# Feature-interaction tower: far products of two blocks on 128 partitions by 128 columns, placed by DMAs

### What is the reference?

```python
def _cin_layer(h, x0, W, b):
    z = jnp.einsum('bhd,bmd->bhmd', h, x0).reshape(bsz, H * M, d)
    out = jnp.einsum('bcd,oc->bod', z, W) + b[None, :, None]
    return jax.nn.relu(out)
e = jnp.stack([tbl_0[ids[:, 0]], ..., tbl_31[ids[:, 31]]], axis=1)   # 1024 x 32 x 64
out0 = _cin_layer(e, e, W0, b0)              # 128 x 1024 weights
direct0 = out0[:, 64:, :]
direct1 = _cin_layer(out0[:, :64, :], e, W1, b1)   # 128 x 2048 weights
z = jnp.sum(jnp.concatenate([direct0, direct1], axis=1), axis=-1)
h = jnp.maximum(jnp.concatenate([z, dense_ctx], axis=1) @ W_top1 + b_top1, 0.0)
h = jnp.maximum(h @ W_top2 + b_top2, 0.0)
y = h @ W_top3
```

### What does the change do?

The 16 far pairs of two blocks are laid out as 128 partitions (2 blocks x 64, four of them to a pair) by 128 columns, not 32 partitions by 512. GpSimd multiplies them there, ScalarE writes one rounded copy, GpSimd subtracts, and three DMAs on SyncE's queue put the low part once and the rounded part twice into one of two stacks of 98 x 512. The far work for blocks t+2 and t+3 is now placed in the even block t (after GpSimd's second and fourth low part), where it was in the odd block. The two gathers of a block are issued at two places, not one behind the other. ScalarE writes the direct rows of layer 0 of two blocks one below the other (partitions 0 to 63 and 64 to 127), so that VectorE's sum is one of 128x512 in place of 64x1024; two copies at the end bring the sums to where the top network reads them. At the start the loads of layer 1's weights, their rounding and their splitting are moved behind the first blocks' loads and products. TensorE's loop body has four blocks in place of two.

```diff
@@ -77,14 +77,19 @@
         emb = sb("emb", [P, 4, 2 * D])
         feat = sb("feat", [P, 2, RT, N])
         prod0 = sb("prod0", [P, Z0 // 2, 2, N])
-        far_x = sb("far_x", [Q, 2, N])
-        far = sb("far", [Q, N])
-        far_stack = sb("far_stack", [STACK, N], fp32r)
+
+        far_x = sb("far_x", [P, 2, N // 4])
+        far = sb("far", [P, N // 4])
+        far_high = sb("far_high", [P, N // 4], fp32r)
+        far_low = sb("far_low", [P, N // 4], fp32r)
+        far_stack = sb("far_stack", [STACK, 2, N], fp32r)
         prod1 = sb("prod1", [P, 2, N])
         full = sb("full", [P, NPOOL, 2, N])
         high = sb("high", [P, NSP, 2, N], fp32r)
         low = sb("low", [P, NSP, 2, N], fp32r)
-        direct0 = sb("direct0", [P, 4, N])
+
+        direct0 = sb("direct0", [P, 2, N])
+        sums0 = sb("sums0", [P, B // 2])
         direct1 = sb("direct1", [P, 4, N])
         top_a = sb("top_a", [P, B])
         top_b = sb("top_b", [P, B])
@@ -206,8 +213,6 @@
             sp.dma_start(w0r_sb, w0_rev).then_inc(w0_loaded, 16)
             sp.dma_start(w0_far_sb[:, :, :, :], w0_far).then_inc(w0_loaded, 16)
             sp.dma_start(b1_sb[:, :], b1).then_inc(b1_loaded, 16)
-            sp.dma_start(w1_sb, w1).then_inc(w1_loaded, 16)
-            sp.dma_start(w1_plain_sb[:, :, :], w1_plain).then_inc(w1_plain_loaded, 16)
 
 
             def load_features(slot, part):
@@ -226,17 +231,28 @@
 
             def load_far(slot):
 
-                for half in range(2):
-                    src = bass.AP(scratch, (2 * slot * F + half * Q // 2) * N,
-                                  [[N, Q // 2], [2 * F * N, 2], [1, N]])
-                    sp.dma_start(far_x[:, half, :], src).then_inc(far_loaded, 16)
+                for u in range(2):
+                    src = bass.AP(scratch, 2 * (slot + u) * F * N, [[P, P // 2], [Q // 2 * N, 2], [1, P]])
+                    sp.dma_start(far_x[P // 2 * u:P // 2 * u + P // 2, :, :], src).then_inc(far_loaded, 16)
+
+            def move_far(slot):
+
+                stack = far_stack[:, slot // 2, :].bitcast(fp32)
+                sp.dma_start(stack[0:Q, :], far_low[:, :].bitcast(fp32)).then_inc(far_moved, 16)
+                for r in (1, 2):
+                    sp.dma_start(stack[Q * r:Q * r + Q, :], far_high[:, :].bitcast(fp32)).then_inc(far_moved, 16)
 
             sp.wait_ge(x_stored, 32)
             load_features(0, 0)
             load_features(0, 1)
             sp.wait_ge(x_stored, 64)
             load_far(0)
-            for part in range(2, len(LOADS)):
+            load_features(0, 2)
+            sp.dma_start(w1_sb, w1).then_inc(w1_loaded, 16)
+            sp.dma_start(w1_plain_sb[:, :, :], w1_plain).then_inc(w1_plain_loaded, 16)
+            sp.wait_ge(far_split, 2)
+            move_far(0)
+            for part in range(3, len(LOADS)):
                 load_features(0, part)
             for part in range(len(LOADS)):
                 load_features(1, part)
@@ -252,12 +268,16 @@
             def step(t, s):
 
 
+
                 wait(sp, x_stored, 32 * min(t + 4, T) if known(t) else 32 * (t + 4))
                 load_features((s + 2) % 4, 0)
                 if s % 2 == 0:
                     if known(t) and t == 0:
                         sp.wait_ge(far_made, 2)
                     load_far((s + 2) % 4)
+                else:
+                    wait(sp, far_split, t + 3)
+                    move_far((s + 1) % 4)
                 wait_product(sp, t, 4)
                 load_features((s + 2) % 4, 1)
                 wait_product(sp, t, 5)
@@ -287,12 +307,11 @@
                 nc.gpsimd.tensor_tensor(low[:, j, :, :], full[:, BY_POOL.index(i), :, :],
                                         high[:, j, :, :].bitcast(fp32), op=ALU.subtract).then_inc(low_by_pool, 1)
 
-            def gather(slot, rows):
-
-                for u in range(2):
-                    nc.gpsimd.indirect_dma_start(emb[:, slot, u * D:u * D + D], None, table,
-                                                 bass.IndirectOffsetOnAxis(ap=rows[:, u:u + 1], axis=0))\
-                        .then_inc(gathered[slot], 16)
+            def gather(slot, u, rows):
+
+                nc.gpsimd.indirect_dma_start(emb[:, slot, u * D:u * D + D], None, table,
+                                             bass.IndirectOffsetOnAxis(ap=rows[:, u:u + 1], axis=0))\
+                    .then_inc(gathered[slot], 16)
 
             def far_product(t):
 
@@ -300,10 +319,11 @@
                 wait(pool, far_split, t)
                 nc.gpsimd.tensor_tensor(far[:, :], far_x[:, 0, :], far_x[:, 1, :], op=ALU.mult).then_inc(far_made, 2)
 
-            def far_low(t):
+            def far_low_part(t):
                 wait(pool, far_rounded, t + 2)
-                nc.gpsimd.tensor_tensor(far_stack[0:Q, :], far[0:Q, :],
-                                        far_stack[0:Q, :].bitcast(fp32), op=ALU.subtract).then_inc(far_split, 2)
+                wait(pool, far_moved, 24 * t)
+                nc.gpsimd.tensor_tensor(far_low[:, :], far[:, :], far_high[:, :].bitcast(fp32), op=ALU.subtract)\
+                    .then_inc(far_split, 2)
 
             def pick_rows(g, par):
                 nc.gpsimd.tensor_copy(rows_now[:, par, :], rows_sb[:, bass.ds(g * 2 * GROUP, 2 * GROUP)])\
@@ -313,37 +333,36 @@
                 for c in range(GROUP):
                     t = g * GROUP + c
                     more = not (known(t) and t + AHEAD >= T)
-                    far_too = c % 2 == 1 and not (known(t) and t == T - 1)
-                    if far_too:
-                        far_product(t + 1)
+                    far_too = c % 2 == 0 and not (known(t) and t == T - 2)
                     for n, i in enumerate(BY_POOL):
                         if c == 2 and n == 2 and not (known(g) and g == G - 1):
 
                             pick_rows(g + 1, 1 - par)
                             wait(pool, rows_picked, g + 1)
                         low_part(t, i)
-                        if n == 0 and far_too:
-                            far_low(t + 1)
-                        if n == 2 and more:
+                        if n == 1 and far_too:
+                            far_product(t + 2)
+                        if n == 3 and far_too:
+                            far_low_part(t + 2)
+                        if n in (0, 2) and more:
 
                             col = 2 * ((c + AHEAD) % GROUP)
                             if known(t):
                                 rows = rows_sb[:, 2 * (t + AHEAD):2 * (t + AHEAD) + 2]
                             else:
                                 rows = rows_now[:, par if c + AHEAD < GROUP else 1 - par, col:col + 2]
-                            gather((c + AHEAD) % 4, rows)
+                            gather((c + AHEAD) % 4, n // 2, rows)
 
             pool.wait_ge(rows_ready, 1)
-            for t in range(2):
-                gather(t, rows_sb[:, 2 * t:2 * t + 2])
-            nc.gpsimd.memset(far_stack[:, :].bitcast(fp32), 1.0).then_inc(ones_set, 1)
-            for t in range(2, 4):
-                gather(t, rows_sb[:, 2 * t:2 * t + 2])
-            for t in range(4, AHEAD):
-                pool.wait_ge(x_stored, 32 * (t - 3))
-                gather(t - 4, rows_sb[:, 2 * t:2 * t + 2])
+            for t in range(AHEAD):
+                if t >= 4:
+                    pool.wait_ge(x_stored, 32 * (t - 3))
+                for u in range(2):
+                    gather(t % 4, u, rows_sb[:, 2 * t:2 * t + 2])
+                if t == 1:
+                    nc.gpsimd.memset(far_stack[:, :, :].bitcast(fp32), 1.0).then_inc(ones_set, 1)
             far_product(0)
-            far_low(0)
+            far_low_part(0)
             group(0, 0)
             group(1, 1)
             with pool.Fori(1, G // 2 - 1) as pair:
@@ -384,12 +403,9 @@
             def round_far(t):
 
                 wait(act, far_made, t + 2)
-                wait(act, out0_ready, t)
-                if known(t) and t == 0:
-                    act.wait_ge(ones_set, 1)
-                for r in range(3):
-                    last = nc.scalar.activation(far_stack[Q * r:Q * r + Q, :], far[:, :], ACT.Copy)
-                last.then_inc(far_rounded, 2)
+                wait(act, far_split, t)
+                wait(act, far_moved, 24 * t)
+                nc.scalar.activation(far_high[:, :], far[:, :], ACT.Copy).then_inc(far_rounded, 2)
 
             def relu0(t):
                 wait(act, out0_ready, t + 1)
@@ -409,7 +425,8 @@
             def relu0_direct(t, slot):
                 wait(act, out0_ready, t + 1)
                 wait(act, summed0, t - 3)
-                nc.scalar.activation(direct0[HID:P, slot, :], out0[HID:P, :], ACT.Relu).then_inc(direct0_ready, 1)
+                rows = slice(HID * (slot % 2), HID * (slot % 2) + HID)
+                nc.scalar.activation(direct0[rows, slot // 2, :], out0[HID:P, :], ACT.Relu).then_inc(direct0_ready, 1)
 
             def relu1(t, slot):
```

(87 more changed lines are left out.)

### What does the profiler show before the change?

How to read it: one execution, slowest core, us unless ns; L and a number is a source line. 1 busy time by engine, 2 the same in 40 slices (tenths; PEclk the granted TensorE clock), 3 DMA queues, 4 the chain that set the end, 5 groups by cost and what they waited for, 6 DMA issues and landing times.

```text
span 2038.8 us, 32138 instructions
## 1 busy us (share of the span) xinstructions
PE 1987.7 (97%) x7128; PEld 1341.4 (66%) x7128; DVE 1924.7 (94%) x1684; ACT 1674.2 (82%) x2272; POOL 1916.6 (94%) x1036
## 2 busy tenths in 40 slices
PE   4999999999999999999999999999999999999999
PEld 2666666666666666666666666666666666666666
DVE  5999999999999999999999999999999999999994
ACT  4888888888888888888888888888888888888885
POOL 6999999999999999999999999999999999999982
PEclk9999999999999999999999999999999999999999
DMA  8666566556656656656665665666566566566550
GB/s 231 172 176 177 156 174 178 162 166 181 168 156 180 175 156 178 172 165 167 176 172 159 175 179 157 173 179 164 163 181 171 154 181 175 157 175 176 163 139 1
DMA packets 237619, 339.52 MB, mean 167 GB/s; under 512 B 47855, under 2 KB 81007, under 8 KB 237458
## 3 DMA queue, kind: packets, MB, share of 16 engines
q1 hardware_dynamic: 192530, 314.02, 55.3%
q10 hardware_dynamic: 36864, 16.79, 3.1%
q0 software_dynamic: 8192, 8.40, 2.3%
HBM read 322.25 MB, written 16.78 MB: 166 GB/s over the span
## 4 chain that ended last, share of the span: by engine, by line
PE 36%; POOL 31%; issue 22%; ACT 6%; DVE 2%; DMA 1%; SPq 1%; POOLq 0%; ACTq 0%; DVEq 0%
POOL low L287 20%; PE out L620 9%; PE out L644 7%; POOL emb L293 7%; PE out L635 6%; PE out L637 6%; PE out L651 5%; ACT high L382 4%; POOL far L301 2%; POOL far_stack L305 2%; DVE full L519 1%; ACT hid L405 1%; SPq L225 1%; PE out L626 1%; ACT direct L412 1%
## 5 line engine op out<-in xcount | busy, mean ns | idle before, releaser
L287 POOL TENSOR_TENSOR low<-full,high 128x1024 fp32r<-128x1024 f32 x640 | 1515.8, 2394 | 18.2 <-ACT high L382 14.4
L519 DVE TENSOR_TENSOR full<-hid,feat 128x1024 f32<-128x1024 f32 x640 | 767.8, 1216 | 13.8 <-ACT hid L398 7.3
L635 PE MATMUL out<-high,w_high 128*128 128x512 f32 x1792 | 761.4, 425 | 4.8 <-ACT high L382 4.8
L382 ACT ACTIVATE high<-full 128x1024 fp32r<-128x1024 f32 x640 | 667.5, 1052 | 107.2 <-DVE full L519 104.1
L637 PE MATMUL out<-high,w_low 128*128 128x512 f32 x1792 | 707.7, 395 | 0.0
L644 PE MATMUL out<-low,w_high 128*128 128x512 f32 x1792 | 617.6, 426 | 21.5 <-POOL low L287 21.5
L620 PE MATMUL out<-prod,w_sb 128*128 128x512 f32 x1024 | 484.7, 596 | 22.4 <-DVE prod L504 22.4
L644 PEld LDWEIGHTS out<-low,w_high 128*128 128x128 f32 x1792 | 333.5, 189 | 195.7 <-issue 77.3
L635 PEld LDWEIGHTS out<-high,w_high 128*128 128x128 f32 x1792 | 338.3, 189 | 109.8 <-issue 23.3
L637 PEld LDWEIGHTS out<-high,w_low 128*128 128x128 f32 x1792 | 338.3, 189 | 103.9 <-issue 30.6
L529 DVE TENSOR_TENSOR low<-full_ps,high 128x1024 fp32r<-128x1024 f32 x256 | 312.1, 1219 | 52.2 <-ACT high L382 48.5
(11 more groups left out here) (72 smaller groups left out, 890.7 us busy)
## 6 DMA issues: line engine op xcount, KB each, us to landing
feat<-features_by_row SPq DMA_DIRECT2D x2304, 128.0 KB, 3.4
features_by_row<-emb ACTq DMA_DIRECT2D x256, 64.0 KB
far_x<-features_by_row SPq DMA_DIRECT2D x128, 64.0 KB, 2.8
emb<-in_table_dram,rows_sb POOLq DMA_INDIRECT x128, 4.3
emb<-in_table_dram,rows_now POOLq DMA_INDIRECT x128, 4.3
full<-in_w_dram SPq DMA_DIRECT2D x1, 1024.0 KB, 8.4
wt_sb<-in_wt_dram SPq DMA_DIRECT2D x1, 512.0 KB, 4.7
w_sb<-in_w_fwd_dram SPq DMA_DIRECT2D x1, 256.0 KB
```

Source lines behind the costliest of these rows:

```text
L287: nc.gpsimd.tensor_tensor(low[:, j, :, :], full[:, BY_POOL.index(i), :, :], high[:, j, :, :].bitcast(fp32), op=ALU.subtract).then_inc(low_ ...
L382: nc.scalar.activation(high[:, j, :, :], src, ACT.Copy).then_inc(high_ready, 1)
L519: nc.vector.tensor_tensor(full[:, n, :, :], hidden, partners, op=ALU.mult).then_inc(full_ready, 1)
L635: nc.tensor.matmul(out1[par][:, :], w1_high[:, j, half, :], high[:, j, half, :], start=(i == 0 and half == 0), stop=False)
```

### What were the times without the change?

| | us |
|---|---|
| median of 3 runs | 2039.59 |
| the profiled execution: its own time | 2040.63 |
| the profiled execution: span of the core | 2038.8 |
| TensorE matmul busy (share) | 1987.7 (97%) |
| VectorE busy | 1924.7 (94%) |
| GpSimd busy | 1916.6 (94%) |
| ScalarE busy | 1674.2 (82%) |
| TensorE idle before the low matmuls (L644), ended by GpSimd's low (L287) | 21.5 in 61 waits |
| GpSimd: gathers (L293), idle before them ended by "issue" | 58.6 in 249 |
| VectorE idle before its low (L529), ended by ScalarE's high (L382) | 48.5 in 90 |
| GpSimd far low part (L305), 64 times | 81.4, mean 1.272 |

### Did it help?

New time over old: 0.9857, so faster.

| | before | after |
|---|---|---|
| median, us | 2039.57 (4 runs) | 2009.66 (4 runs, 2008.98 to 2014.44) |
| ratio | | 0.9857, 95% interval 0.984 to 0.9874 |
| profiled span, us | 2038.8 | 2007.4 |
| TensorE / VectorE / GpSimd / ScalarE busy, us | 1987.7 / 1924.7 / 1916.6 / 1674.2 | 1975.6 / 1873.4 / 1826.0 / 1563.0 |

The account below looks back on a forecast made before the run. The prediction took GpSimd as slightly too slow for TensorE, the floor close beneath. Winning 0.27 of TensorE's 0.34 us idle a pair gives 17 to 18 us, with the start about zero: 2021 us, range 2011 to 2033.

Parts of the forecast that it names:

- the gain is cut off by TensorE: Per pair of blocks: GpSimd loses 1.68 us of work, but TensorE keeps all its matmuls, so only its gaps can be won.
- the size of the gaps: TensorE's idle time in mid-kernel, 6.74 us in 617.2 or 0.34 us a pair, taken as all that can be won: 22 us.
- some of the gaps would stay: VectorE keeps its waits for ScalarE, within 1 us of TensorE's floor, so 0.27 us a pair is won, 17 to 18 us.
- the start: Kernel's start: gathers not competing with weights gain; five more DMAs before later feature loads and a SyncE wait lose; about zero.
- The way to slower: Odd blocks' head: SyncE waits for the far low part, loads come late, TensorE waits 0.5 us a pair; about 2070 us; slower 0.04.
- The two copies at the end: At the kernel's end, the copies that bring the sums to the top network's place cost at most 1 us.

### Why the direction was right and the size too small

The forecast was 2021 us (2011 to 2033), 0.91 for faster; it measured 2009.66 against 2039.57.

**The main cause.** GpSimd's total work per pair of blocks was the limit, slightly above TensorE's, and the change took 1.62 us a pair off it by working on 128 partitions by 128 columns in place of 32 by 512 (two operations of 1272 ns became 461 and 465). Before, from 100 to 1951.6 us, GpSimd was busy 1790.9 us, and 53.9 of the other 60.8 stood before its gathers without a wait for another engine, so it had next to nothing to spare. With 1.42 of the 1.62 us put back, on spare memory, the kernel took 2030.68 us, 21 of the 30 us; about 16 of them are in the pairs and 6 at the start. With VectorE's sum as before it took 2012.09, and with three copies of ScalarE's as well, at the place where they had stood, 2014.02; in both a pair of blocks kept its 30.3 us. So the relief of VectorE and ScalarE, about 0.6 and 1.6 us a pair, bought nothing while GpSimd was relieved. (Their amount, that is: the same three copies put between the last rounding of one block and the first of the next made it 2031.65 us.) With all three loads and the two gathers of a block behind one another again it took 2037.62.

By the pair: 30.87 us before, 30.29 after, 30.54 with GpSimd's 1.42 us back, 30.63 with all loads and the gathers back. The last 0.24 us were put back by no run. GpSimd's far work was still 0.20 us short there, which would make it 30.83 if all of it counts; that part is worked out and not measured.

**Right: the gain is cut off by TensorE.** The prediction said that not the 1.68 us taken from GpSimd but only TensorE's gaps could be won. After the change the chain of waits is TensorE 97% (36% before, with GpSimd 31%), and a pair takes 30.29 us of nothing but matmuls. GpSimd has time to spare: it waits 86.5 us for ScalarE, in 124 waits.

**Wrong: the size of the gaps.** The prediction took TensorE's idle time, 6.74 us in 617.2 or 0.34 us a pair, for all that could be won. This term was mis-sized, and it is the step that failed. A pair went from 30.87 to 30.29 us, by the count of matmul records in 1851.6 us (6597 and 6725, at 110 a pair): 0.58 us. One wait for GpSimd in the kernel before, counted from the start of one matmul to the start of the next, costs 0.58 us: 0.31 are idle time, 0.16 are hidden under the record of the matmul before it (0.39 us long, where the next one in a row starts after 0.23), and 0.11 are a slower step over the two low matmuls behind the gap. The idle time that the prediction read is the first of the three alone. How far that goes is shown by the changed kernel with GpSimd's load back: TensorE was busy 616.87 of 617.2 us and yet it had 2228 matmul records in place of 2242. The Trainium skill, TensorE: Matmul & The Clock Gate, section Step-by-step: what each phase is for, says that the drain of one matmul overlaps the fill of the next and that a single isolated one can't hide it; records of 0.39 us that start 0.23 us apart agree with it, as far as the profile's modelled ends can show it.

**Wrong: some of the gaps would stay.** The prediction expected VectorE, within 1 us of the floor, to keep part of them, and took 0.27 us of 0.34. None stayed: TensorE is busy 617.20 of 617.20 us. Even with its old sum back and 98.2% busy, VectorE cost nothing, since its wait for ScalarE's rounding gave way, from 77.6 to 35.3 us. The waits of an engine that is early are not part of what it needs.

**Wrong by 4 us: the start.** It was counted as about zero. The first layer 0 matmul came earlier, at 17.90 us against 22.45, but by 100 us TensorE had 222 matmul records against 236, some 4 us behind. Part of it is seen: GpSimd stood still for 5.48 us in front of the far product of the next two blocks, which the change places in an even block, and TensorE then waited 2.64 us for the low part behind it; and TensorE ran at half pace longer (four layer 0 matmuls from 36.75 us on took 3.75 us, where four at 42.04 us took 1.88; in the kernel before, those from 35.56 us on took 3.02). Which of the changes at the start brings it was not tried. The sum closes: from the sixth far matmul, the first behind 100 us, to the last, 61 pairs, the time fell from 1883.3 to 1847.9 us, by 35.4; the sixth itself came 4.0 us later; and the span fell by 31.4. The two misses have opposite signs: the pairs gave 35.4 us where 17 to 18 were forecast, and a start that cost nothing would have put the time still further below the range.

The same place makes the other runs hard to read to a few microseconds: with VectorE's sum alone as before, and with ScalarE's copies as well, that wait took 4.2 and 4.5 us, and their 2.4 and 4.4 us above the changed kernel lie there and not in the pairs.

**The gathers.** Before, a second gather right behind the first waited 0.31 us for its issue and not 0.16. Setting them apart was worth 5.9 us in the old kernel (2034.47 against 2040.36), where GpSimd was the limit, and nothing that can be told from noise in the new one (2011.32 with them together, and a pair in 30.29 us either way). Gains of one engine's relief do not add up once another takes over.

**The way to slower** (SyncE's wait for the far split holds up loads) did not come: TensorE waited for the moved rows in only one place, at the first far matmul (28.61 us), the matmul for 2.1 us and its weight load for 3.6. The two copies at the end, for which the prediction allowed 1 us, cost nothing that shows: from the last far matmul's start to the end are 51.9 us in both kernels.

### What carries over to other kernels?

When the engine that feeds TensorE and TensorE itself are nearly level, count TensorE's instructions in a fixed stretch, and take what can be won from its interval when it runs unbroken; its busy share hides short stalls and what each costs behind it. Spread small elementwise work over all 128 partitions before moving it to another engine. Where an engine has time to spare, ask where in its order that time lies: the same 1.55 us of copies on ScalarE cost nothing in the pairs behind a rounding in mid-block (2014.02 us) and about 18 us more between the last rounding of one block and the first of the next (2031.65). And when work moves to another block in a fixed order, look at the first blocks too, where an engine can stand still in front of it.

### What did the hardware show that was not expected?

A VectorE product of 128x368 fp32 whose two inputs both lay in SBUF took 4.34 us on average (64 times) while GpSimd was working through its low parts, where the kernel's own 128x1024 products, one operand in PSUM, took 1.21 us beside the same GpSimd work. It made the kernel 2254 us; without it, with the old sum in its place and the same load on ScalarE, it took 2031.65. GpSimd's low parts kept their 2397 ns. 60 of the 64 products ended 0.4 us behind the second of two low parts in a row: one started at 1026.10 us and ended at 1030.67, the two low parts ran from 1025.51 to 1030.25, and 0.43 us is what 368 columns take at the pace of the 1024. So the product did its work only when GpSimd had ended both. The Trainium skill, SBUF — State Buffer, section Who interferes with whom, states that a VectorE instruction with two SBUF inputs contends with a GpSimd instruction that reads SBUF, and calls the port pair that they share an exclusive lock; these times agree, and VectorE lost here twice in a row. A spare load must have the same kinds of operands as the work that it stands for.

In the kernel before, GpSimd's timeline shows 0.31 us of idle time before a gather that follows another directly and 0.16 before one that follows other work (58.6 us before 249 gathers in all; 41.0 before 250 once they were set apart). The elementwise operation of 498 columns took 1075 ns as a product and 1273 as a subtraction with an fp32r result, though at 128 columns both took 461 to 465.
